# Cross attention of a small decoder block: heads in planes of 32 partitions, direct and transposed scores, batches written out in overlapping stages

### Which function is being tuned?

```python
k, v = split(einsum('bsf,of->bso', ctx, W_src) + b_src) * mask   # per source token
q    = (einsum('btf,of->bto', tgt, W_tgt) + b_tgt) * mask         # tgt: layer norm of the recurrence's output
scores = einsum('bthd,bshd->bhts', q, k) / sqrt(16)               # 8 heads
scores = where(mask == 0, -inf, scores)
upd    = einsum('bhts,bshd->bthd', softmax(scores), v)
out    = concat([tgt, upd]) @ W_out.T + b_out                     # added to the residual
```

### What was edited?

Heads 2j and 2j+1 are put in partitions 32j to 32j+31 of two planes, one head in each plane: 16 rows hold the features, one row of the 32 the maximum, one the mask. Scores come from products of 32 rows, four heads in four row groups and four banks. They are made with queries on the partitions, for the maxima alone, and a second time with source tokens on the partitions, from queries that carry the negated maximum in a spare row; their exponentials need no transpose. The sums come from products with columns of ones, and the division is made on the result. The mask, the source tokens and the padded weights are loaded or made in the earlier stages. The loop over pairs of batches becomes straight code over eight batches, with the values of batch b-1 and the projections of batch b+1 among the stages of batch b. The former operations of the cross attention, shown above, all go; of the diff only the new side is shown here.

```diff
+    loads = [(bufs["mask16"], ap["mask"].rearrange("b (t p) -> (b t) p", p=P)), (wa["raw"], ap["Wa_w"]), (wb["raw"], ap["WB_w"]), (wc["raw"], ap["WC_w"]),
...
+    ALL_LOADED = 16 * (len(loads) + len(bufs["plane_cols"]))
...
+            sp.wait_ge(early, 2)
+            for dst, src in bufs["plane_cols"]:
+                sp.dma_start(dst, src, allow_slow_non_contiguous=True).then_inc(loaded, 16)
+            sp.wait_ge(loaded, ALL_LOADED)
...
...
+            nc.vector.tensor_copy(bufs["mcol"], bank[2][:, P:P + B * NT].rearrange("p (b t) -> p b t", t=NT))
...
+            sp.dma_start(bufs["mrow"], ap["mask"].rearrange("(a b) s -> a (b s)", a=1).broadcast_to([P, B * S])).then_inc(bufs["mask_loaded"], 16)
+            for b in range(B):
+                sp.dma_start(bufs["ctx"][:, b, :, :], ap["ctx"][b].rearrange("(t p) f -> p t f", p=P)).then_inc(bufs["ctx_loaded"][b], 16)
...
+            pool.wait_ge(masks, 2)
+            pool.sem_inc(bufs["passed"], 1)
+            nc.gpsimd.tensor_scalar(bufs["mrow"], bufs["mrow"], 0.0, None, ALU.is_equal).then_inc(masked, 1)
+            pool.wait_ge(masked, 1)
+            nc.gpsimd.tensor_tensor(bufs["mrow"], bufs["mrow"], bufs["is_mask_row"].broadcast_to([P, B * S]), ALU.mult).then_inc(masked, 1)
+            pool.wait_ge(masked, 2)
+            nc.gpsimd.tensor_tensor(bufs["mask_k"], bufs["mask_k"], bufs["mrow"], ALU.add).then_inc(masked, 1)
...
+            nc.scalar.activation(bufs["mask_q"], bufs["mrow"], ACT.Identity, scale=bufs["is_dim"], bias=bufs["is_mask_row"]).then_inc(masks, 1)
+            nc.scalar.activation(bufs["mask_k"], bufs["mrow"], ACT.Identity, scale=bufs["is_dim"], bias=bufs["is_max_row"]).then_inc(masks, 1)
...
 def cross_attention(nc, sb, sem, ap, bank, bufs, XR, TG):
+    ident, ctx = bufs["ident"], bufs["ctx"]
...
+    HP = XH // 2
...
+    qp = [sb(f"q_planes{z}", [P, 2, T]) for z in range(2)]
+    kp = [sb(f"k_planes{z}", [P, 2, S]) for z in range(2)]
+    qa = sb("q_planes_less_max", [P, 2, T])
+    pT = [sb(f"probsT{z}", [P, NT, HP, 2, T]) for z in range(2)]
...
+    def group(j):
+        return slice(2 * XD * j, 2 * XD * (j + 1))
...
         @block.tensor
         def _(pe):
+            def project_q(b):
...
+                for z in range(2):
+                    mm = nc.tensor.matmul(bank[6][:, z * T:(z + 1) * T], bufs["q_planes_w"][:, z, :], TG[:, b, :], start=True, stop=True)
+                mm.then_inc(q_done.sem, 1)
+            def turn_ctx(b):
...
                 for f in range(2):
                     for t in range(NT):
+                        mm = nc.tensor.transpose(bank[7][:, f * S + t * P:f * S + (t + 1) * P], ctx[:, b, t, f * P:(f + 1) * P], ident)
+                mm.then_inc(ct_done.sem, 1)
+            def project_k(b):
...
+                for z in range(2):
+                    for f in range(2):
+                        mm = nc.tensor.matmul(bank[6][:, z * S:(z + 1) * S], bufs["k_planes_w"][:, f, z, :], cT[:, f, :],
+                                              start=(f == 0), stop=(f == 1))
+                mm.then_inc(k_done.sem, 1)
+            def project_v(b):
+                nc.tensor.matmul(bank[7][:, 0:T], bufs["ones_row"], bufs["b_v"].rearrange("a t d -> a (t d)"), start=True, stop=False,
+                                 skip_group_check=True)
                 for t in range(NT):
                     for f in range(2):
+                        mm = nc.tensor.matmul(bank[7][:, tokens(t)], cT[:, f, tokens(t)], bufs["v_w"][:, f, :],
+                                              start=False, stop=(f == 1), skip_group_check=True)
+                mm.then_inc(v_done.sem, 1)
+            def scores(b, t):
                 if t == 0:
+                    pe.wait_ge(q_kept.sem, q_kept.at(b, 2))
+                    pe.wait_ge(k_kept.sem, k_kept.at(b, 2))
+                    pe.wait_ge(exped.sem, exped.at(b - 1, HP))
+                else:
+                    pe.wait_ge(maxed.sem, maxed.at(b, HP))
+                for z in range(2):
+                    for j in range(HP):
+                        mm = nc.tensor.matmul(bank[j][:, z * S:(z + 1) * S], qp[b % 2][group(j), z, tokens(t)], kp[b % 2][group(j), z, :],
+                                              start=True, stop=True)
+                mm.then_inc(scored.sem, 1)
+            def turn_max(b):
+                pe.wait_ge(maxed.sem, maxed.at(b, 2 * HP))
+                for z in range(2):
+                    for t in range(NT):
+                        mm = nc.tensor.transpose(bank[0][:, z * T + t * P:z * T + (t + 1) * P], nm[:, t, z, :], ident)
+                mm.then_inc(nm_done.sem, 1)
+            def scores_T(b, s):
+                if s == 0:
+                    pe.wait_ge(qa_made.sem, qa_made.at(b, 1))
+                else:
+                    pe.wait_ge(pv_kept.sem, pv_kept.at(b - 1, 2))
+                    pe.wait_ge(x3_made.sem, x3_made.at(b - 2, 1))
+                    if b + 1 < B:
+                        pe.wait_ge(k_kept.sem, k_kept.at(b + 1, 2))
+                        pe.wait_ge(v_kept.sem, v_kept.at(b + 1, NT))
+                for z in range(2):
+                    for j in range(HP):
+                        mm = nc.tensor.matmul(bank[4 * s + j][:, z * T:(z + 1) * T], kp[b % 2][group(j), z, tokens(s)], qa[group(j), z, :],
+                                              start=True, stop=True)
+                mm.then_inc(st_done.sem, 1)
+            def values(b, s):
+                if s == 0:
+                    pe.wait_ge(exped.sem, exped.at(b, HP + 2))
+                    pe.wait_ge(v_kept.sem, v_kept.at(b, NT))
+                else:
+                    pe.wait_ge(exped.sem, exped.at(b, 2 * HP))
+                for z in range(2):
+                    for j in range(HP):
+                        nc.tensor.matmul(bank[4][group(j), 0:T], vp[:, b % 2, s, z * P + 2 * XD * j:z * P + 2 * XD * (j + 1)],
+                                         pT[b % 2][:, s, j, z, :], start=(s == 0 and z == 0), stop=(s == 1 and z == 1), skip_group_check=True)
+                for z in range(2):
+                    for j in range(HP):
+                        mm = nc.tensor.matmul(bank[5][group(j), 0:T], bufs["ones_halves"][:, z, :],
+                                              pT[b % 2][:, s, j, z, :], start=(s == 0 and z == 0), stop=(s == 1 and z == 1), skip_group_check=True)
+                if s == 1:
+                    mm.then_inc(pv_done.sem, 1)
+            def out_proj(b):
...
+                nc.tensor.matmul(bank[5][:, 0:T], bufs["wout"]["t"][:, 0, :], TG[:, b, :], start=True, stop=False)
+                nc.tensor.matmul(bank[5][:, 0:T], bufs["wout"]["t"][:, 1, :], up[b % 2][:, :], start=False, stop=True).then_inc(o_done.sem, 1)
+            project_q(0)
+            turn_ctx(0)
+            project_k(0)
+            project_v(0)
+            for b in range(B):
+                scores(b, 0)
+                if b:
+                    values(b - 1, 0)
+                if b + 1 < B:
+                    project_q(b + 1)
+                    turn_ctx(b + 1)
+                scores(b, 1)
+                if b:
+                    values(b - 1, 1)
+                if b + 1 < B:
+                    project_k(b + 1)
+                turn_max(b)
+                if b + 1 < B:
+                    project_v(b + 1)
+                scores_T(b, 0)
+                if b >= 2:
+                    out_proj(b - 2)
+                scores_T(b, 1)
+            values(B - 1, 0)
+            values(B - 1, 1)
+            out_proj(B - 2)
+            pe.wait_ge(x3_made.sem, x3_made.at(B - 2, 1))
+            out_proj(B - 1)
         @block.scalar
         def _(act):
+            def keep_ctx(b):
...
+                nc.scalar.activation(cT[:, :, :], bank[7][:, :].rearrange("p (f s) -> p f s", f=2), ACT.Copy).then_inc(ct_kept.sem, 1)
+            def keep_v(b):
...
                 for t in range(NT):
+                    dst = vp[:, b % 2, t, :].rearrange("p (z w) -> p z w", z=2)[:, :, 0:P].rearrange("p z (j c) -> p z j c", c=2 * XD)
+                    nc.scalar.activation(dst[:, :, :, 0:XD], bank[7][:, tokens(t)].rearrange("p (j z d) -> p z j d", z=2, d=XD),
+                                         ACT.Identity, scale=bufs["mcol"][:, b, t:t + 1]).then_inc(v_kept.sem, 1)
+            def exp(b, s):
+                act.wait_ge(st_done.sem, st_done.at(b, s + 1))
+                act.wait_ge(pv_done.sem, pv_done.at(b - 2, 1))
+                for j in range(HP):
+                    nc.scalar.activation(pT[b % 2][:, s, j, :, :], planes(bank[4 * s + j][:, :]), ACT.Exp,
+                                         scale=float(XD) ** -0.5).then_inc(exped.sem, 1)
+            def keep_out(b):
...
+                nc.scalar.activation(su[b % 2][:, :], bank[5][:, 0:T], ACT.Copy).then_inc(pv_kept.sem, 1)
+                nc.scalar.activation(ou[b % 2][:, :], bank[4][:, 0:T], ACT.Copy).then_inc(pv_kept.sem, 1)
+            keep_ctx(0)
+            keep_v(0)
```

(226 more changed lines are left out.)

92 lines of the change are left out of this document (43 added, 49 removed).

### What does the profiler show before the change?

One profiled execution on the slowest core, in us unless ns is written; L12 is line 12 of the kernel. 1 busy time (PEld: TensorE's weight loads), 2 busy tenths in 40 slices (PEclk: granted clock), 3 DMA queues, 4 the chain that ended last, 5 costly groups with the idle time before them and its releaser, 6 DMA issues. The chain is left out here.

```text
span 2112.8 us, 80561 instructions
## 1 busy us (share of the span) xinstructions
PE 1855.3 (88%) x32778; PEld 1370.7 (65%) x32778; DVE 1675.9 (79%) x3371; ACT 1198.2 (57%) x2229; POOL 1304.7 (62%) x2356
## 2 busy tenths in 40 slices
PE   2346778658999999999999989999899999999995
PEld 1213545436777777777777767777677776777773
DVE  4356656557989898889889898888988888898873
ACT  1302554435766666675666666666666666666652
POOL 0000000078878788787877878787777878778750
PEclk9756888769999999999999999999999999999997
DMA  1000000023222233222332223322223222232220
GB/s 31 11 0 23 16 15 7 0 75 100 71 63 65 64 81 84 62 69 61 79 90 60 68 61 77 94 65 58 70 70 95 69 61 68 61 79 63 62 50 21
DMA packets 121210, 122.70 MB, mean 58 GB/s; under 512 B 54342, under 2 KB 70932, under 8 KB 120852
## 3 DMA queue, kind: packets, MB, share of 16 engines
q1 hardware_dynamic: 120852, 117.67, 22.5%
HBM read 22.14 MB, written 1.05 MB: 11 GB/s over the span
## 5 line engine op out<-in xcount | busy, mean ns | idle before, releaser
L378 POOL TENSOR_TENSOR rotated<-times_cos,times_sin 128x512 f32<-128x512 f32 x384 | 489.3, 1280 | 53.2 <-DVE times_sin L828 53.0
L386 POOL TENSOR_TENSOR rotated<-rotated,inv_norm 128x512 f32<-128x512 f32 x384 | 395.1, 1045 | 7.5
L825 DVE TENSOR_TENSOR times_cos<-bank,rotary_tables 128x512 f32<-128x512 f32 x384 | 261.4, 681 | 132.9 <-ACT squares L459 87.8
L605 PE MATMUL bank<-w_hi,xs_hi 128*128 128x512 f32 x576 | 287.7, 499 | 38.1 <-DVE times_sin L828 17.6
L459 ACT ACTIVATE squares<-bank 128x512 f32<-128x512 f32 x384 | 229.5, 598 | 147.7 <-PE bank L607 142.9
L828 DVE TENSOR_TENSOR times_sin<-bank,rotary_tables 128x512 f32<-128x512 f32 x384 | 261.2, 680 | 0.0
L830 DVE TENSOR_REDUCE sum_squares<-squares 128x8 f32<-128x512 f32 x384 | 259.6, 676 | 0.0
L344 POOL MEMSET three_halves<- 128x32 f32 x1 | 0.1, 124 | 418.9 <-POOLq L1289 418.9
L614 PE MATMUL bank<-ident,rotated 128*128 128x128 f32 x1536 | 243.9, 282 | 5.5 <-ACT qT L477 0.8
L477 ACT ACTIVATE qT<-bank 128x512 f32<-128x512 f32 x192 | 114.9, 598 | 226.5 <-PE bank L614 226.5
L606 PE MATMUL bank<-w_lo,xs_hi 128*128 128x512 f32 x576 | 231.1, 401 | 0.0
(11 more groups left out here) (235 smaller groups left out, 3782.2 us busy)
## 6 DMA issues: line engine op xcount, KB each, us to landing
v_windows<-v_tokens SPq DMA_DIRECT2D x1440, 64.0 KB, 2.0
w_stage<-in_Wqkv_dram SPq DMA_DIRECT2D x36, 256.0 KB, 3.6
w_o<-in_Wo_dram SPq DMA_DIRECT2D x6, 512.0 KB, 4.0
ctx_tok<-in_ctx_dram SPq DMA_DIRECT2D x8, 256.0 KB, 2.7
w<-in_W_dram SPq DMA_DIRECT2D x6, 341.0 KB
x_tok<-in_x_dram SPq DMA_DIRECT2D x8, 128.0 KB, 2.5
mask_rows<-in_mask_dram SPq DMA_DIRECT2D x8, 128.0 KB, 2.9
out_dram<-y_tok SPq DMA_DIRECT2D x8, 128.0 KB, 1.8
```

The source lines that it names most:

```text
L378: nc.gpsimd.tensor_tensor(U[:, f // 4, f % 4, :], tc[:, f % 2, :], ts[:, f % 2, :], ALU.add).then_inc(added.sem, 1)
L386: nc.gpsimd.tensor_tensor(v, v, r, ALU.mult).then_inc(scaled.sem, 1)
L605: nc.tensor.matmul(out, xh[u % 2][:, tok], wh[:, c, :], start=True, stop=False)
L825: nc.vector.tensor_tensor(tc[:, f % 2, :].rearrange("p (h d) -> p h d", d=DH), Dk[k % 2][:, :].rearrange("p (h d) -> p h d", d=DH), cos, A ...
```

### What were the times without the change?

| what | value |
|---|---|
| median time | 2117.83 us |
| the profiled execution: time, span | 2114.57 us, 2112.8 us |
| constants: first load issued, block ended | 0.73 us, 18.6 us |
| issue of one constant load on the SP queue (for a column or a row) | 0.43 us |
| recurrence ended, target norm begun | 164.1 us |
| cross attention: last copy of its targets ended, last residual ended | 178.6 us, 406.7 us |
| layers: begun | 421.7 us |
| 245.0 to 272.4 us, one batch: busy PE, DVE, ACT, POOL | 22.00, 16.28, 13.50, 0.00 us |
| the same stretch: granted clock of TensorE | 0.88 |
| 60 to 164 us (recurrence): granted clock, busy DVE | 0.59, 47.62 us |

### What happened to the run time?

The edit saved 3.8% of the run time.

The changed kernel takes 2038.73 us (median of 4 runs, 2037.56 to 2040.08) against 2118.12 us for the kernel before; the ratio is 0.9623, with a 95% interval of 0.9606 to 0.9639. The forecast was 2040 us, 2022 to 2072.

The account below looks back on a forecast made before the run. The prediction took a chain within each batch, not one engine, to bound the cross attention; the stage falls from 228 to 144 us (minus 84), added costs are 6, so 2117.8 - 78 = 2040 us, 8 in 10 between 2022 and 2072.

Parts of the forecast that it names:

- Four heads' score products run at once: Cross attention: 32 score products of 256 columns per batch, four row groups at once, take 4.2 us of PE.
- products in turns: Rival: row groups of 128 columns alternate; scores take 16.6 us, PE 28.7 per batch, stage stays 230, time about 2126 us.
- PE comes to at most 16.3 us per batch, DVE to 10, ACT to 7, the period to 16: Cross attention, new batch: engines' busy times at most 16.3, 10 and 7 us; PE work in between pushes the chain to about 16.
- values and sums: Cross attention, PE: 1.19 us per 16 products of 128 columns, so about 4.3 us for two calls of 256 columns.
- The chain from a batch's first scores to its first exponentials: Cross attention, one batch: scores, maxima, turn and add, transposed scores, four exponentials and eight handovers, 13.9 us.
- 6 us to fill and 10 to drain: Cross attention's start and end: added to eight batches of about 16 us, they make the stage 144 us against 228.
- Constants, padded weights and GpSimd's mask planes cost 6 us: Outside the cross attention: seven more constant loads at 0.43 us, padded weight copies and mask planes beside the scan, 6 us.
- 84 - 6 = 78: Whole kernel: cross attention 84 us shorter, less 6 us of added costs, gives 78 us off 2117.8.

### Why the prediction held, and where two of its terms did not

The main cause of the 79 us is that a batch of the cross attention takes 15.55 us instead of 27.46, which makes the stage 88.4 us shorter (228.1 to 139.7). Of these 88.4 us, 54.0 are less work of PE (busy 177.1 us before, 123.1 after) and 34.4 less waiting (51.0 us idle before, 16.6 after). Two parts of the change are both needed for it. With all score products in one row group, the kernel took 2194.7 us, and with the batches in sequence 2149.4 (one run each), each slower than the 2118 of the kernel before. How much the dropped transposes, key copies and scaling would bring alone was not run. A part of PE's gain is its clock, which the prediction did not price: a steady batch was granted 0.88 before and 1.00 after. An estimate, 22.0 x 0.88 = 19.4 us, puts up to 2.6 of the 7.4 us by which PE's work per batch fell (22.00 to 14.59) down to it.

*Four heads' score products run at once.* The prediction took this from the layers' products in tiles of 64 rows by 32 columns, and named products in turns as its strongest way to be wrong. In the trace eight products of 256 columns take 1.07 us, so the four calls of a batch 4.3, where 4.2 was forecast; in one row group eight take 3.64 at the same full clock, 3.4 times as long. The Trainium skill's page "TensorE: Matmul & The Clock Gate", section "Measured speedup vs the span model", gives 3.07 times for four row tiles of 512 columns; this trace, with 256 columns, is somewhat above it. The price put on turns, 2126 us with 28.7 us of PE per batch, was far too low: it left out the 16 us to fill and drain the stage, and it left the clock where it was, while PE on 32-row products in turns was granted 0.50 for long stretches, and the period was 39.1 us.

*PE comes to at most 16.3 us per batch, DVE to 10, ACT to 7, the period to 16.* Measured 14.59, 9.46, 6.01 and 15.55. One term of PE's was added up wrong: values and sums at 1.19 us per 16 products of 128 columns are 4.8 us for a batch, not 4.3; they took 3.7. What bounds the stage has changed, from the chain within a batch to PE's own work: 14.59 of 15.55 us, and with the products for the sums left out, 1.73 us of PE, the period fell by 1.73 us. The chain from a batch's first scores to its first exponentials, forecast at 13.9 us, returns once in each period, since the next batch's first scores wait for those exponentials. So without that PE work it is no longer than 13.82 us, the period of the kernel without sums; how much shorter, no run shows.

*6 us to fill and 10 to drain.* The first score products come 10.7 us after the stage begins, most of it at half clock (0.55 in its first 14 us), and 7.5 us pass from the last exponential to the last residual. The eight batches in between take 121.5 us, where eight times 16 was forecast: the first two take 14.2 and 14.9 us. The stage was forecast at 144 us and took 139.7, so the gain was 4 us larger.

*Constants, padded weights and GpSimd's mask planes cost 6 us.* This is the step that missed. Ahead of the stage 12.1 us were lost. 3.4 are in the constants: with seven more loads at 0.43 us the first transposes came 1.9 us later, and the padded copies and marks behind them took 1.5 more. 10.0 are in the recurrence. The inputs between them took 1.4 less (the norm 0.1 more), and that looks like chance of the clock: their projections, 1.06 us a pair at first, took 0.62 from the second batch on, where it was from the fifth in the kernel before, and from the second or the fourth in other traces of the same code. The mask planes were taken as work beside the scan that costs it nothing. In fact three DVE operations of the scan were held up by GpSimd's three passes, 9.7 us in all, and with the passes taken away and the mask made by ACT the same three took 1.5 us together instead of 11.2 and the kernel 2030.2 us. The Trainium skill, page "SBUF — State Buffer", section "Who interferes with whom", has DVE and GpSimd share a pair of ports as an exclusive lock, taken also by a tensor_tensor with both inputs in SBUF while GpSimd reads SBUF; the later one to issue stands until the first is done. For the second and third pass the trace agrees: the two 255-column operations that were issued while such a pass ran ended 0.28 us after its end, at 3.70 and 4.60 us instead of 0.42. For the first pass it agrees in part: the operation beside it with both inputs in SBUF (the scan of 16 rows) took 2.93 us instead of 0.68, but it ended 1.19 us before the recorded end of the pass, and the first of two 1020-column products began within that record and took its usual 1.2 us. Records of GpSimd are rough, so whether that pass ended earlier than its record says stays open. Two operations with one input in PSUM kept their 0.69 and 0.41 us while the first pass ran.

The two misses, 4 us of gain too little and 6 us of cost too little, nearly cancel: 88.4 - 12.1 + 0.7 = 77.0 us in the traces, where 84 - 6 = 78 was forecast. That 2040 lies only 1.3 us from 2038.7 is therefore luck; the period and what makes it short were forecast rightly.

### What carries over to other kernels?

Score products of 32 rows paid here with four heads in four row groups, issued one behind the other; in one row group they cost 3.4 times as much at full clock, and the clock fell as well. So a price for products in turns has to allow for both. Once products are cheap, put the stages of neighbouring batches into each other's waits, then ask anew what bounds the loop: here it was PE, and the 1.73 us taken from PE in a batch came off the period whole. A pass moved to an idle GpSimd is not free while DVE is on the critical path: three passes of 14.5 us cost 9.7 us here, and one of 4.55 us cost a DVE operation up to 4.2. Read the price from DVE's rows, or give the pass to ACT: two such passes of 2.08 us ran beside DVE's reciprocals ahead of the scan, which took 1.75 and 1.74 us as in the kernel before.

### What did the runs show of the hardware?

- PE can be busy without a gap and still be granted half its clock: with 32-row products one after another in one row group, 7.38 of 7.38 us busy at 0.50, and a call that began at 1.00 saw the clock fall before its end. With four row groups at once, beside products of all 128 rows, the steady period (15.55 us, PE busy 14.59) held 1.00.
- A small DVE operation with both inputs in SBUF, issued while GpSimd made a pass over 2048 columns with two inputs there, ended 0.28 us after the pass: 0.42 us became 3.70 and 4.60. With one input in PSUM, two operations beside another such pass kept their 0.69 and 0.41 us.
- A reciprocal of 256 columns takes DVE 1743 ns, against 685 ns for the maxima of 512: eight of them are 14 us of DVE, hidden here since DVE has 6 us to spare in each period.
